# Gated residual kernel: variance in one go, late squares and tanh ahead of tile 0, row turns at the end of their step, brackets moved up

**Trace summary.** One profiled execution on the slowest core, in us unless ns is written; L12 is line 12 of the kernel. 1 busy time (PEld: TensorE's weight loads), 2 busy tenths in 40 slices (PEclk: granted clock), 3 DMA queues, 4 the chain that ended last, 5 costly groups with the idle time before them and its releaser, 6 DMA issues.

```text
span 77.0 us, 1550 instructions
## 1 busy us (share of the span) xinstructions
PE 65.5 (85%) x469; PEld 58.5 (76%) x469; DVE 51.3 (67%) x205; ACT 49.6 (64%) x174; POOL 39.5 (51%) x79
## 2 busy tenths in 40 slices
PE   4992499995999569999999999999999999947820
PEld 4982388883899369998998999899899899747610
DVE  0184015699989992797499199479749959956630
ACT  0070063448459928998799699699879994951430
POOL 7250000059902969839919946973990922728000
PEclk9999999999999999999999999999999999999998
DMA  0989894000044034005901930960520240060535
GB/s 4 240 248 317 272 363 187 0 0 9 0 111 166 0 104 168 4 0 202 334 17 70 339 136 0 294 251 0 209 77 0 83 194 4 0 273 0 207 128 211
DMA packets 4410, 10.04 MB, mean 131 GB/s; under 512 B 689, under 2 KB 1970, under 8 KB 4402
## 3 DMA queue, kind: packets, MB, share of 16 engines
q1 hardware_dynamic: 3408, 9.02, 33.2%
q10 hardware_dynamic: 994, 0.94, 3.9%
HBM read 5.76 MB, written 4.19 MB: 129 GB/s over the span
## 4 chain that ended last, share of the span: by engine, by line
DVE 34%; PE 32%; ACT 13%; DMA 9%; issue 5%; SPq 2%; ACTq 0%
PE bank L808 15%; DVE xg L572 11%; DMA x_sb<-in_x 9%; DVE junk_v L549 7%; ACT junk_a L389 6%; DVE xT_lo L556 4%; DVE gsa L594 3%; DVE wg_lo L629 3%; PE bank L855 3%; PE bank L832 2%; ACT lhs_hi L401 2%; PE bank L815 2%; PE bank L726 2%; PE bank L696 1%; ACT stat L382 1%
## 5 line engine op out<-in xcount | busy, mean ns | idle before, releaser
L296 POOL TENSOR_TENSOR xg<-x_sb,xg_gain 128x1024 f32<-128x1024 f32 x8 | 19.1, 2395 | 14.5 <-DVE xg_gain L562 14.5
L808 PE MATMUL bank<-wg_x,xT 128*128 128x266 f32 x72 | 22.2, 399 | 2.8 <-DVE z L549 2.5
L808 PEld LDWEIGHTS bank<-wg_x,xT 128*128 128x128 f32 x72 | 11.3, 190 | 4.9 <-DVE z L549 4.5
L389 ACT ACTIVATE junk_a<-bank,stat 128x256 f32<-128x256 f32 x32 | 14.9, 472 | 0.0
L309 POOL TENSOR_TENSOR rs<-ve,minus_half 128x4 f32<-128x4 f32 x8 | 8.3, 1038 | 12.2 <-DVE ve L610 12.2
L367 ACT ACTIVATE xT<-bank,gain 128x512 f32<-128x512 f32 x16 | 10.9, 686 | 5.1 <-PE bank L726 5.1
L572 DVE SCALAR_TENSOR_TENSOR xg<-xg,pt,bank 128x256 f32<-128x256 f32 x30 | 13.3, 476 | 1.2 <-PE bank L855 1.2
L549 DVE CUSTOM_DVE_ANT_0 junk_v<-bank,wg_sb 128x256 f32<-128x256 f32 x32 | 13.0, 418 | 0.7 <-ACT bank L383 0.7
L808 PE MATMUL bank<-wg_hi,xT_hi 128*128 128x266 f32 x28 | 13.5, 482 | 0.0
L382 ACT ACTIVATE stat<-bank 128x9 f32<-128x9 f32 x32 | 5.8, 180 | 11.1 <-PE bank L815 11.0
L383 ACT ACTIVATE bank<-bank 128x256 f32<-128x256 f32 x32 | 12.4, 386 | 0.0
(11 more groups left out here) (99 smaller groups left out, 112.2 us busy)
## 6 DMA issues: line engine op xcount, KB each, us to landing
x_sb<-in_x SPq DMA_DIRECT2D x8, 512.0 KB, 3.9
out<-xg SPq DMA_DIRECT2D x6, 512.0 KB, 2.9
out<-xg SPq DMA_DIRECT2D x3, 256.0 KB, 2.0
wv_sb<-in_wvT SPq DMA_DIRECT2D x1, 256.0 KB, 3.1
wo_sb<-in_woT SPq DMA_DIRECT2D x1, 256.0 KB, 5.5
wg_a<-in_wg1T ACTq DMA_DIRECT2D x1, 256.0 KB, 5.8
wg_x<-in_wg1T SPq DMA_DIRECT2D x1, 256.0 KB, 8.5
perm_sb<-in_perm ACTq DMA_DIRECT2D x1, 256.0 KB, 8.5
```

Of the source, the lines that this page charges most:

```text
L296: pool.tensor_tensor(xg[:, b], x_sb[:, x_slot(b, u)], xg_gain[:, b:b + 1].to_broadcast([P, TILES, D]), ALU.mult).then_inc(xg_ready, 1)
L389: nc.scalar.activation(junk_a[:, u, i], e_pair(b, u, i // 2)[:, (i % 2) * D:(i % 2 + 1) * D], ACT.Square, bias=stat[:, u, i, BATCH:BATCH + ...
L808: mm(h_bank[i % 2][:, 0:GATE_COLS], x1, w, start=(n == 0), stop=False)
```

**Starting point.**

| what | value |
|---|---|
| median of 3 runs | 77.8 us (77.7 to 78.46) |
| the profiled execution's own time | 78.88 us |
| its span in the profile | 77.0 us |
| granted TensorE clock, mean | 0.997 |
| busy: PE / DVE / ACT / POOL | 65.5 / 51.3 / 49.6 / 39.5 us |
| chain that ended last, shares | DVE 34%, PE 32%, ACT 13%, DMA 9%, issue 5% |

**Computes.**

```python
x = x + mask(cond) * x                              # per batch and channel: x * gain
v = cond @ Wv.T + bv; a = v @ Wo.T + bo             # one row a per batch
h = gelu(concat([x, a]) @ Wg1.T + bg1, approximate=False)
g = sigmoid(h @ Wg2.T + bg2)                        # one number per token
f = g * a + (1 - g) * x
out = x + (f - mean(f)) * rsqrt(var(f) + 1e-5) * gamma + beta
```

**Modification.** VectorE: the eight variance operations of the previous batch, until now interleaved with logits and combines, run in one go (`variance`) ahead of logit 0; combines 0 and 1 both stand ahead of logit 1. ScalarE: squares 2 and 3 of the previous batch and the tanh go ahead of tile 0; the evacuation of turned block 0 and its copy `xT_hi` go ahead of tile 1, that of block 1 ahead of tile 2. The row turn of the previous batch and its ScalarE copy come at the end of the same step in which its factors are made, instead of after gate 0 of the next step; the VectorE split stays at the start of the next step (in the last steps it moves too). TensorE: `bracket(0)` and `bracket(1)` stand ahead of gate 1 instead of behind it; the row turn now also waits until the bank it shares is read out. The last steps are reordered to match. Nothing that is computed changes.

```diff
@@ -395,9 +395,9 @@
-def rows_high():
-    act.wait_ge(lhs_psum, s - 1)
+def rows_high(b):
+    act.wait_ge(lhs_psum, b + 1)
     nc.scalar.activation(lhs_hi[:], lhs_bank, ACT.Copy).then_inc(lhs_hi_ready, 1)
...
@@ -406,50 +406,46 @@
-behind, done = has(s, 1), has(s, 2)
+behind = has(s, 1)
 first = s == 0
 o = (u + 1) % SLOTS
-if s < LAST:
+if s <= LAST:
+    if behind:
+        square(2, s - 1, o)
+        tanh()
+        square(3, s - 1, o)
     tile(0)
...
         nc.scalar.activation(wg_hi[:], wg_x[:, 0], ACT.Copy).then_inc(wg_hi_ready, 1)
-    if done:
-        rows_high()
-    if behind:
-        tanh()
-        square(2, s - 1, o)
-        square(3, s - 1, o)
-    tile(1)
+if s < LAST:
     evacuate(s + 1, 0, xT[:, o, 0])
...
     nc.scalar.activation(xT_hi[:, o], xT[:, o, 0], ACT.Copy).then_inc(xT_hi_ready, 1)
+    tile(1)
+    evacuate(s + 1, 1, xT[:, o, 1])
     tile(2)
-    evacuate(s + 1, 1, xT[:, o, 1])
     tile(3)
+    if behind:
+        rows_high(s - 1)
     square(0, s, u)
...
 elif s == LAST:
-    tanh()
-    square(2, s - 1, o)
-    rows_high()
-    tile(0)
-    square(3, s - 1, o)
     tile(1)
...
     square(1, s, u)
+    rows_high(s - 1)
     tile(3)
...
     tanh()
-    rows_high()
 else:
     scaled_last(PAIR)
-    rows_high()
+    rows_high(LAST)
     scaled_last(PAIR + 1)
...
@@ -572,9 +568,9 @@
-def rows_split():
-    dve.wait_ge(lhs_hi_ready, s - 1)
+def rows_split(b):
+    dve.wait_ge(lhs_hi_ready, b + 1)
     nc.vector.scalar_tensor_tensor(lhsT[:], lhs_hi[:].bitcast(f32), consts_sb[:, K_NEGLO:K_NEGLO + 1], lhs_bank,
...
@@ -609,17 +605,27 @@
+def variance():
+    var_terms()
+    var_square()
+    var_sum()
+    var_scale()
+    var_done()
 behind, done = has(s, 1), has(s, 2)
...
-if s < LAST:
+if s <= LAST:
     if behind:
         logit(3, s - 1, o)
+    if done:
+        rows_split(s - 2)
     if first:
...
         dve.wait_ge(s_wg2, 16)
-    if done:
-        rows_split()
+    if behind:
+        variance()
     logit(0)
...
@@ -627,24 +633,15 @@
         nc.vector.tensor_tensor(wg_lo[:], wg_x[:, 0], wg_hi[:].bitcast(f32), ALU.subtract).then_inc(wg_lo_ready, 1)
-    if behind:
-        var_terms()
-        var_square()
     if done:
         combine(0)
-    if behind:
-        var_sum()
+        combine(1)
     logit(1)
-    if behind:
-        var_scale()
-    if done:
-        combine(1)
-    if behind:
-        var_done()
     if done:
...
         combine(3)
-    low_part()
+    if s < LAST:
+        low_part()
     if first:
...
@@ -652,35 +649,17 @@
         x_gains(2)
-elif s == LAST:
-    logit(3, s - 1, o)
-    var_terms()
-    rows_split()
-    logit(0)
-    var_square()
-    var_sum()
-    logit(1)
-    var_scale()
-    var_done()
+    if s == LAST:
+        rows_split(s - 1)
+elif s == LAST + 1:
+    logit(3, LAST, o)
     combine(0)
     combine(1)
-    logit(2)
+    variance()
     combine(2)
     combine(3)
-elif s == LAST + 1:
-    logit(3, LAST, o)
-    var_terms()
-    var_square()
-    var_sum()
-    var_scale()
-    var_done()
-    rows_split()
-    combine(0)
-    combine(1)
-    combine(2)
 else:
-    combine(3, s - 3, o)
-    rows_split()
+    rows_split(LAST)
     combine(0)
...
@@ -843,10 +822,11 @@
-def rows_turn():
-    pe.wait_ge(lhs_ready, (s - 1) * 2)
-    mm(lhs_bank, lhs[:, lhs_slot(s - 2, u)], ident, start=True, stop=True, is_transpose=True).then_inc(lhs_psum, 1)
+def rows_turn(b):
+    pe.wait_ge(lhs_ready, (b + 1) * 2)
+    pe.wait_ge(xT_ready, min(b + 3, BATCH) * KB)
+    mm(lhs_bank, lhs[:, lhs_slot(b, b % SLOTS)], ident, start=True, stop=True, is_transpose=True).then_inc(lhs_psum, 1)
...
@@ -862,12 +842,13 @@
-done = has(s, 2)
+behind, done = has(s, 1), has(s, 2)
 if s < LAST:
     gate(0)
+    next_block(0)
     if done:
-        rows_turn()
-    next_block(0)
+        bracket(0)
+        bracket(1)
     if first:
...
@@ -875,12 +856,11 @@
         bracket_rows()
-    if done:
-        bracket(0)
-        bracket(1)
     next_block(1)
...
     gate(3)
+    if behind:
+        rows_turn(s - 1)
     turn_back(0)
...
@@ -888,24 +868,23 @@
     gate(0)
-    rows_turn()
-    gate(1)
     bracket(0)
     bracket(1)
+    gate(1)
     gate(2)
     turn_back(0)
+    rows_turn(s - 1)
     gate(3)
...
 elif s == LAST + 1:
-    rows_turn()
+    bracket(0)
+    bracket(1)
     pe.wait_ge(z_done, BATCH * TILES)
     warm_up(WARM_UP_SQUARES)
-    bracket(0)
-    bracket(1)
 else:
...
     warm_up(WARM_UP_POWER)
-    rows_turn()
+    rows_turn(LAST)
     pe.wait_ge(sq_done, BATCH * TILES)
...
```

**Outcome.** The change makes the kernel slower: 82.12 us median of 4 executions (80.62 to 83.27) against 78.03 us median of 4 (77.7 to 78.46).

The account below looks back on a forecast made before the run. TensorE was taken to set the pace mid-run, idling 0.30 us of each 6.4 us step. The terms summed as 77.8 + 0.2 + 2.2 + 0.4 = 80.6 us, range 79.0 to 82.0.

Parts of the forecast that it names:

- three terms: Losses against the kernel before: five middle steps +0.2 us, turn-back of step 1 +2.2 us, last steps +0.4 us.
- turn-back of step 1: Step 1: TensorE waits for row factors complete near 30.7; the turn-back moves from 28.60 to 30.8, +2.2 us.
- other outcome: Batch 0's rows ready in time, most of gsa's 2.28 us returned, loop a tenth shorter: 76.0 us; chance of faster 0.09.
- The hold-up of gsa: Step 1: VectorE's gsa, 2.28 us beside GpSimd's product, is no longer held; gate 3 starts perhaps 0.8 us earlier.
- The middle: Steady loop from first square to next first square: estimated 6.45 us a step, +0.2 us over five steps.
- The last steps: End of the run: logit 0 behind the whole variance, row turn ahead of gate 3; +0.4 us after a small return.
- almost 3 us of idle TensorE: Step 1, ahead of the turn-back: TensorE idles almost 3 us, and the turn-back moves +2.2 us.

**Why the prediction was right, and what it missed.**

The prediction was 80.6 us, slower; the kernel measured 82.12 us in the median and 80.62 us in its shortest execution, and the ratio to the kernel before was 1.038. The direction and the size of its three terms were borne out. It left out the clock behind an idle stretch: with the wait of step 1 filled by matmuls that nobody reads the median was 80.96 us.

**Main cause.** The kernel is slower because TensorE waits in step 1. There it must now turn the row factors of batch 0 ahead of the turn-back, and these factors stand on GpSimd behind a 2.38 us product that itself waits for a gain copy; TensorE idles 2.86 us. Counted from the first turn of x, the turn-back of step 1 is 2.22 us later than before, out of 2.75 us that the change costs when the clock stays up. The prediction said 2.2 us. When GpSimd alone was told to make the factors first, the loss went (ratio 0.998, 0.993 to 1.003); when the early turn of that one batch was put alone into the kernel before, 1.5 us were lost. So it is shown from both sides. The prediction's other outcome, 76.0 us with the factors ready in time, did not come with them: the first steps gained 0.86 us there, and the middle and the last steps took 0.61 us of it.

**The hold-up of gsa.** The prediction said that a small VectorE operation, held 2.28 us beside GpSimd's product, would run free, and that the gap would show on GpSimd's side instead. It ran in 0.16 us, and gate 3 of step 1 started 17.07 us after the first turn of x instead of 18.03, 0.96 us earlier where 0.8 was said. With the gain copy moved ahead of the variance it was held 2.28 us again, until the product ended. The Trainium skill, page "SBUF — State Buffer", section "Who interferes with whom", says that a VectorE instruction with two SBUF inputs contends with a GpSimd instruction that reads SBUF, and that issue order decides who blocks. By that rule gsa (th and ca, both in SBUF) waits, and the trace agrees.

**The middle.** The prediction put the new loop at 6.45 us a step and the sum over five steps at +0.2 us. With TensorE kept busy through the gap, so that the clock did not interfere, the five steps took 31.84 us against 31.70: +0.14 us, 6.37 us a step. The loop was over-estimated by 0.08 us; the shape was right (TensorE's short wait left gate 0 and went to gate 3, behind the evacuation and xT_hi, 0.22 us instead of 0.30). Nothing is gained there, because TensorE was already busy for all but 0.3 us of a step. That the sum comes so close is partly luck: the prediction spread a small loss over five equal steps of 6.4 us. Step 2 took only 6.07 us before (turn-backs at 28.60 and 34.67) and 6.37 us with the gap filled, so it lost 0.30 us, and the four later steps gained 0.04 us each. Why step 2 was short before is not shown.

**The last steps.** Predicted +0.4 us, measured +0.45 us. The change's order has logit 0 behind the variance and the row turn ahead of gate 3, and the changed kernel idles 0.55 us ahead of gate 2 of the last step for that logit, a wait that the kernel before does not have. Counted from the first square of step 6 (60.94 us before, 64.12 us after), gate 3 of the last step starts after 4.49 us before and 5.15 us after.

**The step that failed: that a TensorE idle time costs only itself.** The prediction foresaw almost 3 us of idle TensorE and gave it no price beyond the 2.2 us by which the turn-back moves. In the profiled execution the granted clock fell to 0.50, the level of 1.2 GHz, for 3 us behind it, and the same five steps took 1.37 us more than with the gap filled (33.21 against 31.84 us). Filling the gap with 46 matmuls that nobody reads kept the clock at 1.00 there and brought the median of four executions from 82.12 to 80.96 us, though the row turn came no earlier. The Trainium skill, page "TensorE: Matmul & The Clock Gate", section "What's actually happening", says that the throttled state is the default and activity releases it. For the release the trace agrees: TensorE was busy throughout from 31 to 35 us, and the clock was 1.00 from 35 us on. The fall showed only after the work had resumed, with 0.92 in the microsecond from 30 us and 0.50 from 31 us.

**What stays open.** One of thirteen executions of the kernel before (80.86 us, mean granted clock 0.972) and three of ten of the one with GpSimd's order turned (up to 81.36 us, 0.957 to 0.975) also had a clearly lowered clock; there is no trace of them, so where it fell in them is not known. With such executions about, four of the kernel with the filled gap are few: that the clock fell behind the gap is shown in the trace of the changed kernel, and that all of its scatter came from this is not. Nor does the clock fall each time: one execution of the changed kernel had a mean clock of 1.00 and took 80.62 us, as did two of the four with the early turn alone in the kernel before (79.33 and 79.72 us).

**What to carry to other kernels.**

When a wait is pulled forward in one engine's order, follow its producer through every engine's queue at the ramp as well as in the steady loop: here each steady step had its factors 0.7 us early, and the one first step, where a table is still being made, made TensorE wait 2.86 us for them. Price an idle stretch of TensorE twice, once as lost time and once as the clock behind it; filler matmuls that nobody reads separate the two. And reorder the engine that feeds together with the one that waits: putting GpSimd's small critical work ahead of its long product recovered all of the loss, though it did not make the new order faster than the old (ratio 0.998).

**What the hardware showed that was not expected.**

With the early row turn alone in the kernel before, TensorE idled 1.57 us, worked about 1.2 us, and idled 1.09 us; the granted clock was 0.50 from 30 to 33 us there too. So the fall did not need one unbroken idle stretch of 2.86 us. In the kernel before the first of these waits stands alone (1.55 us), and the clock stayed at 1.00 behind it. Two windows of the kernel with the early row turn alone:

```profile
28.00:30.00 2.00, 0.91 (x7) 0.89 (x7) 0.48 (x4) 0.45 (x2) 1.92 (x6) 0.90 0.38 150
30.00:31.00 1.00, 1.00 (x6) 1.00 (x5) 0.00 (x0) 0.94 (x4) 1.00 (x1) 0.50 0.00 0
```

The VectorE operation held by GpSimd's product was held for the same length to within 0.01 us (2.28, 2.29 and 2.28 us) in three kernels in which it started 0.1 us behind the product: the kernel before, the one with the early row turn alone, and the one with the gain copy ahead of the variance.
